# Storing x3 in four quarters, three of them normalised by ScalarE, and loading its first group first

### What is the reference?

```python
x = _layernorm(x + _L0_attn_ref(...))
x = _layernorm(x + _L0_xattn_ref(x, ctx_1024, ...))
x = _layernorm(x + _L0_ffn_ref(x, L0_ffn_phi, L0_ffn_W, L0_ffn_b), axis=-1)      # x3
x = _layernorm(x + _L1_attn_ref(x, L1_attn_w, ...), axis=-1)                     # the decoder's first block
x = _layernorm(x + _L1_xattn_ref(x, ctx_1024, ctx_1024, mask_B_ik0, ...), axis=-1)
x = _layernorm(x + _L1_ffn_ref(x, L1_ffn_weight, ...), axis=-1)

def _layernorm(x, axis=-1, eps=1e-05):
    m = jnp.mean(x, axis=axis, keepdims=True)
    v = jnp.var(x, axis=axis, keepdims=True)
    return (x - m) / jnp.sqrt(v + eps)
```

### What was edited?

The change block normalises and stores in quarters of 8 batches. For the first three, VectorE makes shift = -mean x rstd and ScalarE applies x x rstd + shift in place; the fourth is normalised by VectorE. The moves of the transposed weights are spread behind the quarters (7, 6, 6 and 4 of them). The quantisation of the one weight comes behind the second quarter's statistics. In the decoder the load of x3 for group 0 is issued ahead of the seven weight loads.

```diff
--- before.py
+++ after.py
@@ -1142,13 +1142,14 @@
     HC = HID // P
     HD = ins["L1_xattn_Wq"].shape[2]
     HP = P // HD
-    HB = B // 2
+    QB = B // 4
     LN2 = 0.6931471805599453
     su = Space(nc, ctx, "change")
     inv = su.sbuf("inv", [S, B])
-    norms = [Norm(su, f"_{h}", HB) for h in range(2)]
+    norms = [Norm(su, f"_{h}", QB) for h in range(4)]
+    shift, shifted = su.sbuf("shift", [S, 3, QB]), su.sem("shifted")
     held, stored = su.sem("held"), su.sem("stored")
-    norm_step = Steps(su.sem("norm_step"), 8 + 2 * (HB + HB))
+    norm_step = Steps(su.sem("norm_step"), 8 + 2 * B)
 
     rows = {n: su.sbuf(f"{n}_rows", [P, DC, D]) for n in ("Wk", "Wv", "Wr", "Wcr")}
     wck_rows, wcv_rows = su.sbuf("wck_rows", [P, HC, D]), su.sbuf("wcv_rows", [P, DC, HID])
@@ -1180,8 +1181,8 @@
     jobs += [(weights.lin_wT[:, c, :], [quant["xs"][:, r, c * P:(c + 1) * P] for r in range(DC)], (lin_ready, 1)) for c in range(DC)]
     turning = Turning(nc, ctx, su, ident, jobs)
 
-    def half(h):
-        return slice(h * HB, h * HB + HB)
+    def quarter(h):
+        return slice(h * QB, h * QB + QB)
 
     with nc.Block() as block:
         @block.sync
@@ -1190,10 +1191,10 @@
                 sp.dma_start(destination, source).then_inc(lin_loaded, 16)
             for destination, source in loads:
                 sp.dma_start(destination, source).then_inc(loaded, 16)
-            for h in range(2):
-                sp.wait_ge(norms[h].ready, HB)
-                sp.dma_start(x3[half(h)].rearrange("b s d -> s b d"), X2[:, half(h), :]).then_inc(stored, 16)
-            sp.wait_ge(stored, 2 * 16)
+            for h in range(4):
+                sp.wait_ge(norms[h].ready, QB)
+                sp.dma_start(x3[quarter(h)].rearrange("b s d -> s b d"), X2[:, quarter(h), :]).then_inc(stored, 16)
+            sp.wait_ge(stored, 4 * 16)
 
         @block.tensor
         def _(pe):
@@ -1211,10 +1212,17 @@
             nc.scalar.activation(w_tweak[:, :, :], w_tanh[:, :, :], ACT.Exp, scale=0.5 * LN2).then_inc(tweaks, 1)
             nc.scalar.activation(weights.act_tweak, act_tanh[:, :], ACT.Exp, scale=0.5 * LN2).then_inc(tweaks, 1)
             turning.ring.open(act)
-            make_rstd(nc, act, norms[0], 0)
-            turning.move(act, 0, HC)
-            make_rstd(nc, act, norms[1], 0)
-            turning.move(act, HC, len(jobs))
+            turns = (0, 7, 13, 19)
+            for h in range(3):
+                make_rstd(nc, act, norms[h], 0)
+                act.wait_ge(shifted, h + 1)
+                for b in range(QB):
+                    x = X2[:, h * QB + b, :]
+                    nc.scalar.activation(x, x, ACT.Identity, scale=norms[h].rstd[:, b:b + 1], bias=shift[:, h, b:b + 1]
+                                         ).then_inc(norms[h].ready, 1)
+                turning.move(act, turns[h], turns[h + 1])
+            make_rstd(nc, act, norms[3], 0)
+            turning.move(act, turns[3], len(jobs))
 
         @block.vector
         def _(dve):
@@ -1230,13 +1238,17 @@
             norm_step.done(dve, nc.vector.tensor_reduce(weights.of_parity, weights.of_head.rearrange("p (h a) -> p a h", a=2), AX.X, ALU.add))
             norm_step.done(dve, nc.vector.tensor_scalar(weights.of_parity, weights.of_parity, -float(HD) ** -0.5, None, ALU.mult))
             norm_step.done(dve, nc.vector.reciprocal(inv[:, :], mixed[:, :, D]))
-            for h in range(2):
-                for b in range(h * HB, h * HB + HB):
+            for h in range(4):
+                for b in range(h * QB, h * QB + QB):
                     norm_step.raised(nc.vector.scalar_tensor_tensor(X2[:, b, :], mixed[:, b, 0:D], inv[:, b:b + 1], X2[:, b, :],
                                                                     ALU.mult, ALU.add))
                 norm_step.settle(dve)
-                take_moments(nc, dve, norms[h], norm_step, lambda engine: engine.sem_inc(held, 1), X2[:, half(h), :])
-                if h == 0:
+                take_moments(nc, dve, norms[h], norm_step, lambda engine: engine.sem_inc(held, 1), X2[:, quarter(h), :])
+                if h < 3:
+                    dve.wait_ge(norms[h].rstd_ready, 1)
+                    nc.vector.scalar_tensor_tensor(shift[:, h, :], norms[h].moments[:, :, 0], -1.0, norms[h].rstd[:, :],
+                                                   ALU.mult, ALU.mult).then_inc(shifted, 1)
+                if h == 1:
                     dve.wait_ge(tweaks, 4)
                     step.start(0)
                     fp4_scale(nc, dve, step, lin_w, quant["p2"], blocks["amax"][:, :, :], blocks["power"][:, :, :], w_tweak[:, :, :],
@@ -1246,8 +1258,7 @@
                     fp4_round(nc, dve, step, quant["xs"][:, :, :], quant["p2"][:, :, :], quant["rounded"][:, :, :])
                     nc.vector.tensor_tensor(by_block(quant["xs"]), by_block(quant["rounded"]), spread(blocks["scale"]), ALU.mult
                                             ).then_inc(lin_ready, 1)
-            for h in range(2):
-                normalise(nc, dve, norms[h], 0, X2[:, half(h), :], X2[:, half(h), :])
+            normalise(nc, dve, norms[3], 0, X2[:, quarter(3), :], X2[:, quarter(3), :])
 
         @block.gpsimd
         def _(pool):
@@ -1538,7 +1549,9 @@
                         first = g * G + start
                         return slice(first, first + size) if isinstance(g, int) else bass.ds(first, size)
 
-                    if name == "statA" and j == 0:
+                    if name == "statA" and j == 0 and isinstance(g, int) and g == 0:
+                        pass
+                    elif name == "statA" and j == 0:
                         sp.wait_ge(to_dve.moved, done(to_dve, "vc1", g - 1))
                         after_first(sp, norm_c.moments_ready, g, g * G)
                         sp.dma_start(x3_in[:, :, :], x3[where(0, G)].rearrange("b s d -> s b d")).then_inc(x3_loaded, 16)
@@ -1547,6 +1560,7 @@
                         sp.dma_start(ctx_rows[:, j % 2, :, :].rearrange("p t d -> p (t d)").unsqueeze(1),
                                      ins["ctx_1024"][where(j, 1), 0:KEYS].rearrange("b (p t) d -> p b (t d)", p=ROWS)).then_inc(ctx_loaded[j % 2], 16)
 
+                sp.dma_start(x3_in[:, :, :], x3[0:G].rearrange("b s d -> s b d")).then_inc(x3_loaded, 16)
                 for c in range(DC):
                     for n, tile in (("Wq", xq), ("Wk", xk), ("Wv", xv)):
                         sp.dma_start(tile[:, c, :].rearrange("p (h e) -> p h e", h=HEADS),
```

### What does the profiler show before the change?

How to read it: one execution, slowest core, us unless ns; L and a number is a source line. 1 busy time by engine, 2 the same in 40 slices (tenths; PEclk the granted TensorE clock), 3 DMA queues, 4 the chain that set the end, 5 groups by cost and what they waited for, 6 DMA issues and landing times. The chain is left out here.

```text
span 3092.2 us, 48875 instructions
## 1 busy us (share of the span) xinstructions
PE 2650.3 (86%) x14958; PEld 2151.0 (70%) x14958; DVE 1751.4 (57%) x3811; ACT 1244.7 (40%) x2877; POOL 387.2 (13%) x278
## 2 busy tenths in 40 slices
PE   6888888849999999999999996258888889888886
PEld 3666666549888888888888885136666666666665
DVE  1322233245666666666666665537676776767754
ACT  2333322234444444444444441225454454544543
POOL 0000000121111111111111110011121211112110
PEclk9999999879999999999999998577977878788786
DMA  5222222002232322222222223300000000000000
GB/s 145 64 65 64 64 64 58 29 24 65 73 86 77 82 76 76 76 76 76 76 76 76 76 75 101 67 4 14 16 5 14 7 16 16 5 14 7 18 8 7
DMA packets 170853, 157.93 MB, mean 51 GB/s; under 512 B 32866, under 2 KB 164460, under 8 KB 170764
## 3 DMA queue, kind: packets, MB, share of 16 engines
q1 hardware_dynamic: 166668, 153.29, 18.8%
q10 hardware_dynamic: 4096, 3.67, 0.4%
HBM read 82.44 MB, written 7.34 MB: 29 GB/s over the span
## 5 line engine op out<-in xcount | busy, mean ns | idle before, releaser
L899 PE MATMUL experts_bank<-experts_w,experts_slotsT 128*128 128x256 f32 x2048 | 480.2, 380 | 0.8 <-DMA experts_bias<-in_L_ffn_b 0.8
L899 PEld LDWEIGHTS experts_bank<-experts_w,experts_slotsT 128*128 128x128 f32 x2048 | 383.1, 190 | 52.8 <-DMA experts_bias<-in_L_ffn_b 1.2
L1043 DVE SCALAR_TENSOR_TENSOR mixed<-mixed,experts_rescale,experts_bank 112x257 f32<-112x257 f32 x512 | 234.2, 475 | 228.0 <-PE experts_bank L909 227.7
L868 PE MATMUL experts_bank<-experts_phi,x2T 128*112 128x128 f32 x2048 | 251.8, 278 | 46.0 <-DMA experts_phi<-in_L_ffn_phi 32.0
L909 PE MATMUL experts_bank<-experts_y,experts_combineT 128*112 128x257 f32 x1024 | 285.4, 384 | 3.7 <-DMA experts_y<-experts_y_mixed 1.9
L868 PEld LDWEIGHTS experts_bank<-experts_phi,x2T 128*112 128x112 f32 x2048 | 242.2, 181 | 54.4 <-issue 34.9
L879 PE MATMUL experts_bank<-experts_dispatch,X 112*128 112x128 f32 x2048 | 260.0, 278 | 3.9 <-POOL experts_dispatch L1058 3.9
L879 PEld LDWEIGHTS experts_bank<-experts_dispatch,X 112*128 112x128 f32 x2048 | 254.9, 194 | 11.5 <-POOL experts_dispatch L1058 4.2
L1058 POOL TENSOR_TENSOR experts_dispatch<-experts_dispatch,experts_factors 112x1024 f32<-112x1024 f32 x48 | 112.0, 2364 | 1030.6 <-DVE experts_factors L1017 1030.6
L1034 DVE TENSOR_TENSOR experts_y_mixed<-experts_bank,experts_bias 128x512 f32<-128x512 f32 x256 | 176.1, 688 | 114.6 <-PE experts_bank L899 101.2
L923 ACT ACTIVATE experts_slotsT<-experts_bank 128x512 f32<-128x512 f32 x256 | 152.8, 597 | 175.0 <-PE experts_bank L879 175.0
(11 more groups left out here) (310 smaller groups left out, 4452.5 us busy)
## 6 DMA issues: line engine op xcount, KB each, us to landing
experts_y<-experts_y_mixed SPq DMA_DIRECT2D x1024, 64.0 KB, 2.0
experts_w<-in_L_ffn_W SPq DMA_DIRECT2D x16, 1024.0 KB, 5.5
attn_key_scale<-in_x SPq DMA_DIRECT2D x32, 448.0 KB, 9.0
attn_ctx_rows<-in_ctx SPq DMA_DIRECT2D x8, 1500.0 KB
experts_bias<-in_L_ffn_b SPq DMA_DIRECT2D x16, 512.0 KB, 6.3
attn_bias<-in_fside_BxSxS SPq DMA_DIRECT2D x8, 656.2 KB, 19.2
short_ctx_rows<-in_ctx SPq DMA_DIRECT2D x32, 128.0 KB, 2.1
attn_x_in<-in_x SPq DMA_DIRECT2D x8, 448.0 KB, 11.1
```

The lines of the kernel that those rows point to most:

```text
L868: last = nc.tensor.matmul(bank[0:S, i * SLOTS:(i + 1) * SLOTS], x2T[:, k, b * S:(b + 1) * S], phi[:, k, :], start=(k == 0), stop=(k == DC ...
L899: last = nc.tensor.matmul(bank[:, i * D:(i + 1) * D], slotsT[:, k, (2 * pair + i) % HELD, n, :], w[:, n, k, :], start=(k == 0), stop=(k == ...
L1043: nc.vector.scalar_tensor_tensor(sums, sums, rescale[:, j:j + 1], outs.banks[j % 2][0:S, 0:D + 1], ALU.mult, ALU.add).then_inc(outs.moved, 1)
```

### How fast was the old version?

| what | value |
|---|---|
| median of 3 runs | 3080.85 us (3069.35 to 3090.86) |
| profiled execution, its own time | 3094.24 us |
| its span | 3092.2 us |
| PE busy | 2650.3 us (86%) |
| DVE busy | 1751.4 us (57%) |
| ACT busy | 1244.7 us (40%) |
| mean granted clock of TensorE | 0.887 |

### What did the forecast say?

In the change block VectorE was to set the pace and the stores the end; at the decoder's start VectorE waits for x3. 3080.85 - 6 (block) - 8.5 (x3) gave about 3066 us, 3050 to 3082 in 8 of 10.

### What happened to the run time?

Change in run time: +0.29%.

| what | before | changed kernel |
|---|---|---|
| median of 7 runs | 3077.32 us (3069.35 to 3090.86) | 3088.4 us (3082.72 to 3092.99) |
| ratio to before, 95% interval | | 1.0029 (1.0016 to 1.0043) |
| profiled execution, its own time | 3094.24 us | 3090.64 us |
| its span | 3092.2 us | 3088.9 us |

A forecast was written before the change was run, and what follows sets the result against it.

The forecast's parts named there:

- The block was to end 6 us sooner: End of the change block: only one quarter's store left behind the last normalise, decoder starts near 1959 instead of 1965.27 us.
- x3 was to come 8.5 us sooner after the start of the decoder: Decoder start: x3 issued 8.7 us sooner, ahead of seven weight loads, landing about 4.4 later; 8.5 us won.
- Behind it the first group is a chain of latencies, so the shift should carry through.: Decoder from its first group on: the 6 and 8.5 us won ahead of it should reach the kernel's end.
- The sum: Whole kernel: 3080.85 - 6 - 8.5, about 3066 us, 0.5% faster.
- The strongest way to a slower kernel is the granted clock.: Decoder: two more slices at one tenth less PEclk cost about 20 us, to about 3087 us; no own chance given.

### Why was the prediction wrong?

The main cause of the measured 0.3% is the length of VectorE's program. The change takes 19 instructions out of it ahead of the decoder's loop, 2941 instead of 2960, so that the loop begins at another place in that program. There VectorE stands idle a second time whenever the loop goes back to its top (a stand, for short): 1.5 us between the first two statistics of a group and their aggregate, 9.2 us in six returns. The decoder as a whole takes 1127 to 1135 us in the five profiles with the stand and 1106 to 1114 in the six without. In two pairs that differ by nothing but ten VectorE operations on a single column, it is 17.7 and 20.6 us longer with the stand, and the medians are 21 and 28 us longer. That is more than the 14.65 us which the change wins. How the loop's place makes the stand is argued below, that it does is shown.

- **The block was to end 6 us sooner.** Right: from its first instruction to the decoder's first it took 53.3 us instead of 58.9. VectorE's normalising was over 47.0 us behind the block's start; 46.7 had been forecast. Only ScalarE's passes were dearer, 0.5 us each (4.04 for eight) instead of 0.4, which cost nothing.
- **x3 was to come 8.5 us sooner after the start of the decoder, by its load ahead of the weights.** Right: the first statistics came 4.2 us behind the start instead of 13.2, and with the early load alone the kernel took 3074.9 us instead of 3083.8, 9 us less.
- **"Behind it the first group is a chain of latencies, so the shift should carry through."** This step failed, though not in the first group, which took 113.8 us against 113.4. It carried the 14.5 us unchanged to the end of the kernel, with nothing for what the change does to the decoder's loop; the decoder, 1113.7 us in the profile before, took 1134.7. The waits of VectorE show what came in its place: 9.2 us in six stands that end in no wait that the profile shows. From 2000 to 2900 us, over six returns, the queue that brings instructions carried 40 packets instead of 34. In all eleven profiles it is so: 34 or 35 packets without the stand and 40 with it, two at each return without it and three with it. The loss follows the length of VectorE's program and nothing else that was tried. The changed kernel with ten VectorE operations on a single column, which delay nothing, took 3066.6 us, the same kernel without them 3094.4 on the same chip. The kernel before, with 19 VectorE instructions left out and none of the change, took 3104.9 us against 3083.7. Ten single-column operations on VectorE behind those brought it back to 3083.4, and ten on ScalarE in the changed kernel left it as slow as it was (3093.4).
- **The sum.** With the stand padded away the changed kernel stands at a ratio of 0.9948 (0.9931 to 0.9966), that is 16 us won, where the prediction had 14.5 from the block and the load. The two terms were of the right size; a term for the loop was missing.
- **"The strongest way to a slower kernel is the granted clock."** The time given for it, about 3087 us, lies close to the measured 3088.4 by luck. The clock isn't what the stands come from: the changed kernel's mean clock was no lower over its whole profile (0.892 against 0.887) nor over five steady groups (0.82 against 0.80), which still took 9.2 us more, and at about the same clock a group with the stand took 129.4 us instead of 126.2, or 133.4 instead of 129.8. It has a part at the end: in the last stretch, which has no such stand, 7 us were lost at a clock of 0.73 against 0.78. From the last return to the end every kernel with the stand took 228 to 232 us at 0.74 or 0.75, every one without it 218 to 222 at 0.76 to 0.79. So of the 17.7 and 20.6 us in the two pairs the stands themselves are 9.4 and 9.6. The rest comes and goes with the loop's place too, as nothing else differs within a pair, but how a stand of 1.5 us makes a group 3 us longer and the end slower stays open: nothing was run that leaves the stands and holds the clock.

The Trainium skill bears on this in "Runtime: NRT & Kernel Launch", section "Instruction fetch mechanics": each engine's instructions are streamed in blocks of 16 KiB, that is 256 instructions, and a taken branch to a target outside the loaded window has to fetch its block before the engine goes on. The trace agrees as far as it can: VectorE stands 2.9 us at each of the six returns of the loop, in every kernel, and two packets come on the instruction queue around it. The same section calls crossing a block boundary mostly hidden; by these runs that doesn't hold right behind a taken branch, where 1.5 us stood open each time. That a boundary lies there is argued, not shown: it is read from the stand's place, two operations behind the loop's top, from its vanishing with 11 more instructions, and from the third packet. As to the size, the packets here are 8 KB each (0.28 MB in 34), half of the 16 KiB, and the stand comes with one of them; here the measurement decides.

### What carries over to other kernels?

When a change adds or removes instructions ahead of a loop, the loop's place moves for that engine, and a loop whose first operations all the others wait for can gain or lose a stand at each return: in both profiles look for waits that end in "issue" at the operations just behind the loop's top, and try a few empty operations ahead of it before judging the change. A sum over the changed stretch is right for the stretch only: check the untouched rest by its own length from a fixed mark (here the first statistics to the end), as it can outweigh the gain. An experiment that adds a delay by adding instructions moves code as well; it needs a partner with the same instructions and no delay.

### What did the hardware show unexpectedly?

- The return of this loop costs VectorE time in which it waits for nothing but, by the packets on the instruction queue, its next instructions: 2.9 us at every return in all kernels (17.1 us in all), and 1.5 us more where the loop lies badly, with a third packet of 8 KB.
- Ten single-column operations on an engine made a 3.1 ms kernel 28 us faster (3094.4 to 3066.6 us): they do no useful work and only move the loop behind them.
- Most of the decoder's steady groups have one of two lengths: 126.2 us at a granted clock of 0.85 and 129.8 at 0.80 in kernels without the second stand, 129.4 at 0.84 and 133.4 at 0.80 with it.
- A VectorE tensor_scalar over 1024 float32 columns took 0.72 us, with the wait between two of them, where one over 256 columns took 0.33. Behind the change block's last normalise, 17 and 10 such operations of 1024 columns were to delay the decoder by 15 and 7 us and did so by 7.8 and 1.6; the ten took 7.24 us, most of it while the last store was landing.
